# Last LSTM: input and bias products in halves over all eight places, unread products of 256 columns

**Profile.** The page is one execution under the profiler, slowest core; times in us unless marked ns, Lnnn a source line. Parts: engine busy times, 40 slices in busy tenths (PEclk is TensorE's granted clock), DMA queues, the critical chain, the costliest instruction groups (busy, mean ns, idle before and its releaser), DMA issues. The chain is left out here.

```text
span 2017.3 us, 28216 instructions
## 1 busy us (share of the span) xinstructions
PE 1772.8 (88%) x6999; PEld 1120.4 (56%) x6999; DVE 1321.7 (66%) x5422; ACT 929.8 (46%) x2523; POOL 319.0 (16%) x732
## 2 busy tenths in 40 slices
PE   7999999994766688799966999999999768999998
PEld 5777777772322244332354777777767654555554
DVE  5666665558888879797487888883165584444443
ACT  3673555442733333323222666666666633333322
POOL 1222222220000000000010333333333010000000
PEclk6555777556877799899957999999999876999999
DMA  5000000000000000000000000000000000000000
GB/s 173 1 1 1 1 1 1 1 1 0 0 0 0 0 0 0 0 0 0 30 13 0 1 0 0 0 0 0 0 1 1 1 1 0 11 11 21 10 10 21
DMA packets 14558, 16.04 MB, mean 8 GB/s; under 512 B 1780, under 2 KB 11768, under 8 KB 13816
## 3 DMA queue, kind: packets, MB, share of 16 engines
q1 hardware_dynamic: 14456, 14.95, 2.7%
HBM read 10.75 MB, written 4.19 MB: 7 GB/s over the span
## 5 line engine op out<-in xcount | busy, mean ns | idle before, releaser
L1319 PE MATMUL psum<-wide,Wih 128*128 128x512 f32 (+1 forms) x504 | 325.5, 764 | 118.2 <-DVE win_o L1373 60.1
L1592 PEld LDWEIGHTS psum<-Whh,hT 128*128 128x128 f32 x2048 | 248.3, 192 | 61.7 <-issue 55.4
L1592 PE MATMUL psum<-Whh,hT 128*128 128x128 f32 x2048 | 249.3, 275 | 0.0
L1575 PE MATMUL psum<-wide,Wih 128*128 (+1 forms) x516 | 242.7, 593 | 1.1 <-PEq L1499 1.1
L1319 PEld LDWEIGHTS psum<-wide,Wih 128*128 128x128 f32 x504 | 105.3, 213 | 248.8 <-issue 103.0
L1623 ACT ACTIVATE scaled<-psum,weight 128x128 f32<-128x128 f32 x512 | 145.9, 369 | 125.3 <-PE psum L1592 125.2
L1644 POOL TENSOR_TENSOR total<-total,scaled 128x512 f32<-128x512 f32 x112 | 143.2, 1279 | 244.2 <-ACT scaled L1623 244.2
L233 PE MATMUL psum<-tab 128*128 128x256 f32 x312 | 174.8, 663 | 0.0
L1609 ACT ACTIVATE hT<-psum,b 128x512 f32<-128x512 f32 x258 | 167.7, 696 | 6.9 <-PE psum L1575 5.7
L1322 PE MATMUL psum<-win_o,Whh 128*128 128x512 f32 (+1 forms) x288 | 139.2, 566 | 0.0
L1771 PEld LDWEIGHTS psum<-lstm_state,lstm_V 128*128 128x128 f32 x768 | 99.4, 196 | 68.6 <-DVE lstm_state L1843 55.3
(11 more groups left out here) (545 smaller groups left out, 3237.1 us busy)
## 6 DMA issues: line engine op xcount, KB each, us to landing
out<-x SPq DMA_DIRECT2D x16, 256.0 KB, 3.4
tab<-in_tables SPq DMA_DIRECT2D x1, 1378.5 KB, 6.0
Wih<-in_Wih SPq DMA_DIRECT2D x1, 1024.0 KB, 4.9
Whh<-in_Whh SPq DMA_DIRECT2D x1, 1024.0 KB, 7.1
Wih<-in_W SPq DMA_DIRECT2D x1, 1024.0 KB, 5.9
Whh<-in_W SPq DMA_DIRECT2D x1, 1024.0 KB, 7.9
L_gnn_Wg<-in_L_gnn_Wg SPq DMA_DIRECT2D x2, 64.0 KB, 5.3
L_gnn_W<-in_L_gnn_W SPq DMA_DIRECT2D x2, 64.0 KB, 3.2
```

The lines of the kernel that those rows point to most:

```text
L1319: mm = T.matmul(bank[4 * j + gate][:, 0:cols], wih[:, w], at(p, batches, count, i * 2 + j, s), start=True, stop=s == 0)
L1575: T.matmul(bank[2 * (n % 2) + c][:, :], prm["W1"][:, e * HIDDEN + c * N:e * HIDDEN + (c + 1) * N], xnT[:, bass.ds(g, 1), :].rearrange("p a ...
L1592: mm = T.matmul(bank[4 + e % 2][:, at], hT[e % 2][c][:, at], prm["W2"][:, w:w + DIM], start=c == 0, stop=c == 1)
```

**Starting point.**

| | before |
|---|---|
| median of 3 runs | 2018.5 us (2014.3 to 2018.8) |
| the profiled execution: its own time | 2019.06 us |
| its span in the profile | 2017.3 us |
| TensorE (PE) busy | 1772.8 us, 88% |
| VectorE (DVE), ScalarE (ACT), GpSimd (POOL) busy | 1321.7, 929.8, 319.0 us |
| L1771 recurrent products, x768 | 109.5 us busy, mean 280 ns |
| L1780 unread products, x256 | 113.8 us busy, mean 528 ns |

**Computes.**

```python
def step(carry, xs):
    h, c = carry
    xi_t, xf_t, xg_t, xo_t = xs          # x_t @ U_gate + b_gate
    i_t = sigmoid(xi_t + h @ V_i)
    f_t = sigmoid(xf_t + h @ V_f)        # not used by what follows
    g_t = tanh(xg_t + h @ V_c)
    o_t = sigmoid(xo_t + h @ V_o)
    c_new = h * c + i_t * g_t
    h_new = o_t * tanh(c_new)
    return ((h_new, c_new), h_new)
x = x + hs                                # hs: h of all steps
```

**Modification.** An input or bias product of 512 columns becomes two of 256. The twelve halves of the next half's gates are laid over all eight places: two on each even place, one on each odd one (it was one whole product on the places 0 to 5, none on 6 and 7). The unread product has 256 columns, and 384 as before in the first six steps. The recurrent products, the transposes and the work of the other engines stay.

```diff
+                HW = GW // 2
...
-                def inputs(t, half, k, part):
+                def inputs(t, half, k, part, side):
...
-                    w = slice(k * N, (k + 1) * N)
+                    w, to = slice(k * N, (k + 1) * N), gates[half][:, k, side * HW:(side + 1) * HW]
                     if part == 0:
-                        T.matmul(gates[half][:, k, :], U3[:, w],
-                                 XN[:, bass.ds(t, AHEAD), :].rearrange("d a b -> d (a b)"),
-                                 start=True, stop=False, skip_group_check=True)
+                        T.matmul(to, U3[:, w],
+                                 XN[:, bass.ds(t + side * (AHEAD // 2), AHEAD // 2), :].rearrange("d a b -> d (a b)"),
+                                 start=side == 0, stop=False, skip_group_check=True)
                     else:
-                        T.matmul(gates[half][:, k, :], b3[:, w], ones_row[:], start=False, stop=False,
-                                 skip_group_check=True)
+                        T.matmul(to, b3[:, w], ones_row[:, 0:HW], start=False, stop=False, skip_group_check=True)
+
+                PIECES = [(k, part, side) for k in range(3) for side in range(2) for part in range(2)]
+
+                def pieces_of(place):
+
+                    first = place // 2 * 3 + place % 2 * 2
+                    return PIECES[first:first + 2 - place % 2]
...
-                        if place < 6:
-
-                            inputs(i * STEPS + (half + 1) * AHEAD, 1 - half, place // 2, place % 2)
-
-
-                        T.matmul(rows[(j // 2 + 1) % 2][:, N:4 * N], ident,
-                                 XN[:, 0:6, :].rearrange("d a b -> d (a b)"),
+                        for k, part, side in pieces_of(place):
+                            inputs(i * STEPS + (half + 1) * AHEAD, 1 - half, k, part, side)
+                        wide = 3 * N if first and j < 6 else 2 * N
+                        T.matmul(rows[(j // 2 + 1) % 2][:, N:N + wide], ident,
+                                 XN[:, 0:wide // B, :].rearrange("d a b -> d (a b)"),
                                  start=True, stop=True, skip_group_check=True)
```

More of the change, by code:

```diff
@@ L1758, in to_rows @@
                     T.transpose(rows[k % 2][:, 0:N], total[k % 2][:], ident).then_inc(rows_ready, 1)
-                for k in range(3):
-                    inputs(0, 0, k, 0)
-                    inputs(0, 0, k, 1)
+                for k, part, side in PIECES:
+                    inputs(0, 0, k, part, side)
                 def turn(i, first):
```

**Estimate beforehand.** The prediction took TensorE's queue to bound three of eight steps in the last recurrence and the state chain the rest; 20 us from steps plus 5 us from clock falls made 25 us less, 1994 us, range 1984 to 2005.

**After the run.** The edit saved 0.89% of the run time.

The changed kernel takes 2000.2 us (median of 7 runs, 1994.4 to 2006.2) against 2018.8 us for the kernel before in the same session (7 runs, 2014.3 to 2021.8): a ratio of 0.9911, 95% interval 0.9893 to 0.993. The profiled execution took 1999.66 us. The stages ahead of the last LSTM did not move: its first product starts at 1680.66 us, before at 1680.75.

The account below looks back on a forecast made before the run.

Parts of the forecast that it names:

- Which steps were bound by TensorE: Last recurrence before the change: places 1, 3 and 5, 2.70 us each, end with TensorE's queue; the others about the state chain.
- All steps on the chain afterwards, at 2.23 us, 20 us saved: Last recurrence: every step takes recurrent product, sigmoid, cell, tanh and state, 2.23 us; 1.26 us times 15.5 halves saved.
- 0.43 us less of column time: Even places of the last recurrence: 0.43 us less column time, not all gained, for an estimated 2.1 us per step.
- the forecast 1.26: Each half of eight steps: 1.41 us removed from three steps, some 0.15 us added, leaving 1.26 us saved.
- The doubt that short products push even places past the chain: Even places: twice as many short products, a weight load each, could add 0.1 us each, 6 us in all.
- The clock: Last recurrence: without the waiting pair, places 6 and 7, four falls to 1.2 GHz of 1.4 us vanish, 5 us.
- Its rival: Odd steps' new waits drop the clock about twice per half: 42 us lost against 20, about 2036 us; slower given 0.07.

**Why the prediction was right, and where its steps missed.**

The forecast was 1994 us, 25 us below the time before; measured were 18.6 us (2018.8 to 2000.2), and 19.5 between the two traces. Below, a half is eight steps, and its places are numbered 0 to 7.

**The main cause.** The change does two things that pay more together than by themselves. Cutting the unread product from 384 to 256 columns takes 0.15 to 0.21 us out of each step that TensorE's queue ends. Made alone it gave 2025.6 us against 2015.8 before, because on the two places without input products (6 and 7) TensorE waited 0.89 and 0.75 us and its clock fell to 1.2 GHz six times, for 21.8 us. Spreading the halved products over all eight places removes that pair of waiting steps. Made alone it gave 2008.5 us against 2015.8, with 4.3 us of falls gone from the loop and only 2.3 us out of its steps. With both, the 15 halves behind the first take 272.55 us instead of 290.65: 13.8 us from shorter steps and 4.3 from three falls that no longer occur. With the halved products of the changed kernel put back on six places it took 2026.9 us against 2016.7 before, with 22.1 us of falls; that edit also changes their order. With the bias contracted over 128 rows, where the order makes no difference to the starts, the kernel with the halved products spread had no fall, and the one with whole products on six places had five falls, 8.0 us.

**Which steps were bound by TensorE: right.** The forecast read from the idle time ahead of the recurrent products that three steps of eight, 2.70 us each, are ended by TensorE's queue, and the others by the chain through the state. These three fell to 2.13 us (2.23 on place 1 in every other half).

**All steps on the chain afterwards, at 2.23 us, 20 us saved: this step failed.** It put an even place, with two halved products, at 2.1 us. It takes 2.40 to 2.46 us and is bound by TensorE. The forecast also counted 0.43 us less of column time there, where 128 columns fewer are 0.21 us (two places fell from 2.61 to 2.40 by the cut alone, with the spread in place). That slip is not what failed: without the one-row cost 2.07 us would have been right. The error was to leave out what a short one-row product costs beside its columns. Each even place holds one one-row bias product, and the weight loads into it and out of it are not hidden: 0.33 us by the starts (2.40 against an estimated 2.07 us for the same four groups of products with the bias contracted over 128 rows, where the last of them is taken at 0.43 us as the one ahead of it). The kernel before had three such products in eight steps; the change has six, so it pays twice for what the forecast counted nowhere. The odd places went the other way, 2.13 us instead of 2.23: behind a step that TensorE ends, the weights of the recurrent products are loaded in time, and their first sigmoid starts 0.59 us behind their start instead of 0.69. In sum an undisturbed half was shortened by 0.94 us on the mean (19.26 to 18.32), not by the forecast 1.26, and the loop saved 13.8 us of the forecast 20. The doubt that short products push even places past the chain, priced at 6 us in all, is what came, and its reason was the rows of the product, not the number of weight loads: with as many products and the bias over 128 rows the even places take 2.26 us.

The Trainium skill, "TensorE: Matmul & The Clock Gate", section "Step-by-step: what each phase is for", says that TensorE pulls a weight load ahead of running products when the row groups do not conflict or the load goes to the background buffer. The traces agree for 128-row products in a row, where the load starts 0.21 us ahead, and show no such lead into or out of a one-row product. The same page, section "LDWEIGHTS (loading the stationary operand)", says that the number of rows does not change a load's time; the trace of the changed kernel nearly agrees, from 1720 us on 182 ns for a load of the one-row bias product and 190 for one of the input product.

**The clock: right in kind, near in size.** The forecast had four falls of 1.4 us that the spread removes; there were three, 4.3 us. Its rival, that the new waits of the odd steps would let the clock fall twice a half (2036 us), did not come: two of the four odd places wait 0.32 us, the other two hardly at all, and the granted clock is 1.00 in the loop. With the unread products left out of the loop altogether the clock fell once, stayed at 1.2 GHz, and the kernel took 2094.1 us.

**Missed altogether: the start of the stage.** The twelve halved products ahead of the first step take 13.80 us where six whole ones took 12.02, at 1.2 GHz, for the same one-row cost (1.15 us each instead of 2.00 for twice the columns; in a row of 128-row products at 1.2 GHz one of them takes 0.85). In the first eight steps the clock rose 3.5 us earlier (at 1702.7 instead of 1706.2 us, worked out from the granted clock of stretches of 5 us), and these steps took 3.0 us less. That shorter first half was there in all profiles with halved one-row products (22.61 us with the unread product left at 384 columns, 21.23 with the halves put back on six places, 22.27 without unread products in the loop) and not with whole ones (25.29 us twice). What in the halving brings the clock up earlier was not isolated. The two terms nearly cancel, 1.2 us in all, so it is luck that leaving both out did not move the forecast.

**What to carry to other kernels.**

Here a filler product that held the clock up could be cut with gain only once no two steps in a row waited long for the state: two waits of 0.89 and 0.75 us in a row let the clock fall, four steps apart 0.32 us each did not. So look where the waits stand together, and not only at their mean. An even spread alone did not hold the clock either: with no filler left in the loop it fell once and stayed at 1.2 GHz (2094.1 us). A product that contracts over one row (a bias against a row of ones) costs more than its columns: padded with zeros to 128 rows it took the changed kernel from 0.9911 to 0.9857 of the time before, about 11 us (12.8 us of the stage in the profiles), so price it by its start-to-start time between its neighbours, and do not split it without counting both of its ends. When steps alternate between two bounds, relief on one of them is partly given back by the other: 0.2 us off the even steps brought 0.1 us more on the odd ones.

**What was not expected of the hardware.**

**A busy TensorE is not enough to raise the clock.** With the unread products left out of the loop, TensorE was listed as busy for 40 of 40 us in each of nine stretches in a row, at a granted clock of 0.50. Whether it would have risen with 128-row bias products there was not run. With one-row bias products the 12 to 14 us of products ahead of the first step run at 1.2 GHz from end to end, and the clock rises only 19 to 26 us into the stage. With the same products over 128 rows it rises after 5 us. In the kernel with the unread cut, this alone shortened the falls from 21.8 to 8.0 us, in one profile of each. The Trainium skill, "TensorE: Matmul & The Clock Gate", section "What's actually happening", says that the clock follows how busy TensorE has been; the measurements differ from that as far as busy means the profile's busy time. What in a one-row product makes the difference was not measured.

**Falls have two lengths.** With one-row products in the loop a fall costs 1.1 to 1.6 us or, when steps at 1.2 GHz follow on each other, 5.4 to 5.9 us with the same steps of 4.00, 4.54 and 3.84 us each time, in two kernels. How much time is lost to falls seems to differ from run to run of one kernel: the ten runs with the unread cut alone lie between 2015.8 us, at a mean granted clock of 0.832, and 2033.5 us, at 0.821. Only one of them was profiled, so the falls of the others were not counted.

**Loads between one-row products are cheap.** Two one-row halves back to back, with the same weights, took 1.05 us at 2.4 GHz from the first start to the next product, as one whole product did. So the price is paid where one-row and 128-row products meet.
